# Gated cross-attention with LoRA experts: transposed input from the host, centred weights, and a folded down projection

## The diff under test

The host hands over x and the context twice, by tokens and transposed (`x_dim`, `ctx_dim`), with weights and tables laid out as the tiles are, and takes the output in tile order. Raw transposed x is split into high and low parts and goes straight into the query projection. The mean over the 512 values is taken out of the weights instead (`centre_wq`, and `centre_down` for the down projection), and the row factor is applied to the logits inside `minima`. The down projection is a sum in one bank: centred down weights times raw x, plus `wod` (output weights times centred down weights, made once on the chip) times the attention output; the row factor of the second norm enters in `final`. Only the first row of a batch is still normalised and turned, for the router. The raw context is projected to keys and values in one product with tokens on the partitions; rotation and scaling follow, and only the keys are turned back. x has three buffers, keys, values and query scratch two each. The fixed order on all engines is new; the logits of head i+1 stand ahead of the transposes of head i, now also into the next chunk.

```diff
+def kernel(**inputs):
...
+    x = _np.asarray(inputs["x"]).reshape(N, T, P, D)
+    ctx = _np.asarray(inputs["ctx_1024"]).reshape(B, NG, KT, P, D)
+    give("in_x_tok_dram", x.transpose(0, 2, 1, 3))
+    give("in_x_dim_dram", x.reshape(N, CH, KC, P).transpose(0, 3, 2, 1))
+    give("in_ctx_tok_dram", ctx.transpose(0, 3, 1, 2, 4))
+    give("in_ctx_dim_dram", ctx.reshape(B, NG, GK, KC, P).transpose(0, 4, 1, 3, 2))
...
 @block.gpsimd
-            def xn(c, cc, half, reuse):
-                hold(pool, "ln1_scales", c * 6 + half * 3 + 3)
-                for t in range(half * T // 2, (half + 1) * T // 2):
-                    if reuse:
-                        hold(pool, "ty_full", (c - 2) * T + t + 1)
-                    pool.tensor_scalar(norm[:, t, :], xb[cc][:, t, :], nm1[:, t:t + 1], rs1[:, t:t + 1],
-                                       ALU.add, ALU.mult).then_inc(s["xn_ready"], 1)
...
+            def x_low(c, home, ks):
+                for k in ks:
+                    pool.wait_ge(s["x_hi"], 4 * c + k + 1)
+                    pool.tensor_tensor(xT[home][1][:, k, :], xraw[:, k, :], xT[home][0][:, k, :].bitcast(F32), ALU.subtract)\
+                        .then_inc(s["x_done"], 1)
...
 @block.vector
+            def centre_wq(f):
+                dve.wait_ge(s["mq_full"], f + 1)
+                for k in range(KC):
+                    dve.scalar_tensor_tensor(out=raw_q[:, f, k, :], in0=raw_q[:, f, k, :], scalar=rms1[:, k:k + 1],
+                                             in1=lg[:, f * 512:f * 512 + GK], op0=ALU.mult, op1=ALU.subtract)\
+                        .then_inc(s["wc_ok"], 1)
...
+            def centre_down():
+                dve.wait_ge(s["mdn_full"], 1)
+                dve.tensor_tensor(wd32[:, :, :], raw_dn,
+                                  db[:, 0:ER].rearrange("p (o n) -> p o n", o=1).to_broadcast([P, KC, ER]), ALU.subtract)\
+                    .then_inc(s["wd_ok"], 1)
...
+                def minima(i):
+                    c, h = divmod(i, NH)
+                    if h == 0:
+                        dve.wait_ge(s["bias_ok"], c // 2 + 1)
+                    if i < 2:
+                        dve.wait_ge(s["wq_ok"], 4 * i + 4)
+                    else:
+                        dve.wait_ge(s["tp_full"], 2 * i - 2)
+                    for qt in range(T):
+                        if h == 0 and qt % 2 == 0:
+                            dve.wait_ge(s["rs_ok"], 2 * c + qt // 2 + 1)
+                        dve.wait_ge(s["lg_full"], 2 * i + qt // 2 + 1)
+                        dve.tensor_tensor_reduce(probs[:, i % 2, qt, :], lg[:, qt * GK:(qt + 1) * GK], bias[:, c // 2 % 2, :],
+                                                 rs1[:, c % 2, qt:qt + 1], 3.4e38, ALU.add, ALU.min,
+                                                 lmin[:, i % 2, qt:qt + 1]).then_inc(s["lg_min"], 1)
...
+            def final(c, t):
+                x2 = xb[c % RING][:, t, :]
+                dve.wait_ge(s["up_full"], 4 * c + t + 1)
+                dve.wait_ge(s["aff_ready"], 4 * c + t + 1)
+                dve.scalar_tensor_tensor(out=x2, in0=up_bank(c, t)[:, :], scalar=ln2s[:, c % 2, 1, t:t + 1], in1=x2,
+                                         op0=ALU.mult, op1=ALU.add).then_inc(s["fin_done"], 1)
...
 @block.tensor
-            def turn_norm(t, full):
-                for k in range(KC):
-                    last = turn(tbank[t % 2][:, k * P:(k + 1) * P], norm[:, t, k * P:(k + 1) * P])
-                last.then_inc(s[full], 1)
-            def tx(n, between=None):
-                for t in range(T):
-                    if t == 2 and between:
-                        between()
-                    if t >= 2:
-                        pe.wait_ge(s["tx_done"], n * T + t - 1)
-                    pe.wait_ge(s["xn_ready"], n * T + t + 1)
-                    turn_norm(t, "tx_full")
-            def ty(c, between=None, batch=None):
-                for t in range(T):
-                    if t == 2 and between:
-                        between()
-                    if t == 2 and batch is not None:
-                        router(batch, c)
-                    if t < 2:
-                        pe.wait_ge(s["fin_done"], c * T + T)
-                    else:
-                        pe.wait_ge(s["ty_done"], c * T + t - 1)
-                    pe.wait_ge(s["y_ready"], c * T + t + 1)
-                    turn_norm(t, "ty_full")
...
-            def down(c, batch=None):
-                pe.wait_ge(s["ty_done"], (c + 1) * T)
-                if batch is not None:
-                    pe.wait_ge(s["rt_read"], batch + 1)
-                product(qbank[:, :], lambda p, k: wdn[p][:, k, :], lambda q, k: xT[q][:, k, :], KC)\
-                    .then_inc(s["dn_full"], 1)
...
+            def wq_mean(f):
+                pe.wait_ge(s["q_in" + str(f)], 16)
+                sums(lg[:, f * 512:f * 512 + GK], lambda k: rms_mean[:, k:k + 1].to_broadcast([P, P]),
+                     lambda k: raw_q[:, f, k, :]).then_inc(s["mq_full"], 1)
+
+            def down_mean():
+                pe.wait_ge(s["dn_in"], 16)
+                sums(db[:, 0:ER], lambda k: ones[:, :], lambda k: raw_dn[:, k, :]).then_inc(s["mdn_full"], 1)
+
+            def out_down():
+
+                pe.wait_ge(s["wot_in"], 16)
+                pe.wait_ge(s["wd_ok"], 1)
+                for h in range(NH):
+                    last = sums(ob[:, h * ER:(h + 1) * ER], lambda k: raw_o[:, k, h * HD:(h + 1) * HD], lambda k: wd32[:, k, :])
+                last.then_inc(s["wod_full"], 1)
+
+            def q_proj(c, h, home):
+                n = 4 * c + h
+                if h == 0:
+                    pe.wait_ge(s["wq_ok"], 4)
+                elif n == 2:
+                    pe.wait_ge(s["wq_ok"], 8)
+                for k in range(KC):
+                    if h == 0:
+                        pe.wait_ge(s["x_done"], 4 * c + k + 1)
+                    for j, (p, q) in enumerate(((0, 0), (0, 1), (1, 0))):
+                        last = pe.matmul(q_bank(n)[:, :], wq[p][:, k, h * HD:(h + 1) * HD], xT[home][q][:, k, :],
+                                         start=(k == 0 and j == 0), stop=(k == KC - 1 and j == 2), skip_group_check=True)
+                last.then_inc(s["q_full"], 1)
...
+            def keys_values(u):
+                pe.wait_ge(s["wkv_ok"], KC)
+                pe.wait_ge(s["c_done"], 2 * u + 2)
+                for kt in range(KT):
+                    product(db[:, kt * GK:(kt + 1) * GK], lambda p, k: cT[p][:, k, kt * P:(kt + 1) * P],
+                            lambda q, k: wkv[q][:, k, :], KC).then_inc(s["kv_full"], 1)
+
+            def turn_keys(u):
+                pe.wait_ge(s["k_sum"], u + 1)
+                for kt in range(KT):
+                    last = turn((enc if u == 0 else ob)[:, kt * P:(kt + 1) * P], k_rot[:, kt, :])
+                last.then_inc(s["kt_full"], 1)
...
+            def down_x(c, home):
+                product(db[:, :], lambda p, k: wdn[p][:, k, :], lambda q, k: xT[home][q][:, k, :], KC, stop=False)\
+                    .then_inc(s["dx_full"], 1)
+
+            def down_e(c):
+                product(db[:, :], lambda p, h: wod[p][:, h, :], lambda q, h: eT[q][:, (4 * c + h) % HEADS, :], NH, start=False)\
+                    .then_inc(s["dn_full"], 1)
...
+                    logits(i + 1)
+                    turn_probs(i)
+                    if first:
+                        q_read(2)
+                        q_proj(0, 3, 0)
+                    else:
+                        pe.wait_ge(s["pv_done"], i)
+                        pe.wait_ge(s["wod_ok"], 1)
+                        down_e(c - 1)
+                    weigh(i)
+                    if first:
+                        pe.wait_ge(s["v_done"], 2)
+                        pe.wait_ge(s["k_sum"], 1)
+                        down_mean()
+                    else:
+                        pe.wait_ge(s["wo_ok"], NH)
+                        if c >= 2:
+                            pe.wait_ge(s["fin_done"], 4 * (c - 1))
+                        out_proj(c - 1, 0)
+                        q_read(n)
+                        out_proj(c - 1, 1)
+
+                    logits(i + 2)
+                    turn_probs(i + 1)
+                    if not last:
+                        if first:
+                            q_read(3)
+                        else:
+                            pe.wait_ge(s["res_done"], 4 * (c - 1) + 2)
+                        q_proj(c + 1, 0, (c + 1) % 2)
+                    if odd:
+                        turn_first(c // 2)
+                    weigh(i + 1)
+                    if odd:
+                        router(c // 2)
+                    elif not first:
+                        pe.wait_ge(s["res_done"], 4 * (c - 1) + 1)
+                        out_proj(c - 1, 2)
+
+                    logits(i + 3)
+                    turn_probs(i + 2)
+                    if odd:
```

(202 more changed lines are left out.)

2017 lines of the change are left out of this document (962 added, 1055 removed).

## The computation

```python
x = x + tanh(g_xattn[0]) * attn(layernorm(x), ctx, mask)
x = x + tanh(g_ffn[0]) * ffn(layernorm(x))

def attn(x, mem, mask):                      # 4 query heads of 128, one key/value head, 1024 keys
    xn, mn = rmsnorm(x, rms_scale), rmsnorm(mem, rms_scale)
    q, (k, v) = xn @ q_w, mn @ kv_w
    q, k = rope(q) * 128 ** -0.5, rope(k)
    p = softmax(where(mask, q @ k.T, -2.4e38))
    return (p @ v) @ out_w                   # summed over heads

def ffn(x):                                  # 8 experts of rank 16
    gates = softmax(top2(x[:, 0, :] @ router_w.T))          # one choice for a batch
    return x + sum_e gates[e] * (x @ lora_down[e].T) @ lora_up[e].T
```

## Baseline

| | before |
|---|---|
| time, median of 3 | 499.62 us (499.3 to 499.81) |
| profiled execution: its own time, its span | 499.47 us, 497.7 us |
| busy: TensorE, VectorE, ACT, POOL | 425.3, 350.4, 255.2, 239.9 us |
| mean granted TensorE clock | 0.971 |
| chain that ended last | TensorE 48%, VectorE 12%, ACT 10%, issue 7%, POOL 6%, DMA 3% |
| HBM read, written | 15.88 MB, 8.39 MB |

### Its profile

The page is one execution under the profiler, slowest core; times in us unless marked ns, Lnnn a source line. Parts: engine busy times, 40 slices in busy tenths (PEclk is TensorE's granted clock), DMA queues, the critical chain, the costliest instruction groups (busy, mean ns, idle before and its releaser), DMA issues.

```text
span 497.7 us, 7773 instructions
## 1 busy us (share of the span) xinstructions
PE 425.3 (85%) x2285; PEld 350.6 (70%) x2285; DVE 350.4 (70%) x859; ACT 255.2 (51%) x596; POOL 239.9 (48%) x494
## 2 busy tenths in 40 slices
PE   0167858998999989999999899989999999978863
PEld 0156746787788778877878778877878788866642
DVE  1645567678968788588877886679777976767332
ACT  1334546447654665556635765456544764474130
POOL 2430344347636474457544663377353762544240
PEclk9996959999999999999999999999999999999979
DMA  7470000011040201020041102020301002002002
GB/s 213 155 205 2 0 1 1 1 43 42 2 152 4 81 2 73 13 86 1 20 132 44 43 1 87 1 85 1 125 27 52 35 1 86 0 1 77 9 3 90
DMA packets 18033, 24.85 MB, mean 50 GB/s; under 512 B 5424, under 2 KB 7480, under 8 KB 17856
## 3 DMA queue, kind: packets, MB, share of 16 engines
q1 hardware_dynamic: 17920, 24.27, 15.0%
q0 software_dynamic: 64, 0.00, 0.0%
HBM read 15.88 MB, written 8.39 MB: 49 GB/s over the span
## 4 chain that ended last, share of the span: by engine, by line
PE 48%; DVE 12%; ACT 10%; issue 7%; POOL 6%; DMA 3%; SPq 0%; DVEq 0%; POOLq 0%; ACTq 0%
PE tp L1200 16%; PE bank L1200 13%; PE lg L1200 9%; ACT probs L579 4%; PE enc L1332 3%; PE bank L1205 3%; DMA probs<-in_ctx_dram 3%; DVE xT_l L778 2%; ACT pT_h L550 2%; PE tp L1205 2%; DVE probs L837 2%; ACT xT_h L550 2%; PE enc L1200 2%; DVE st L786 1%; ACT norm L591 1%
## 5 line engine op out<-in xcount | busy, mean ns | idle before, releaser
L386 POOL TENSOR_SCALAR probs<-probs,lrec 128x256 f32<-128x256 f32 x128 | 58.8, 477 | 77.2 <-DVE lrec L843 71.2
L579 ACT ACTIVATE probs<-probs,lmin 128x256 f32<-128x256 f32 x128 | 63.7, 500 | 47.8 <-DVE lmin L837 47.8
L1205 PE MATMUL bank<-ident,norm 128*128 128x128 f32 x256 | 39.1, 288 | 25.3 <-POOL norm L376 16.6
L778 DVE TENSOR_TENSOR xT_l<-bank,xT_h 128x512 fp32r<-128x512 f32 x64 | 42.4, 685 | 18.8 <-ACT xT_h L550 18.5
L1205 PEld LDWEIGHTS bank<-ident,norm 128*128 128x128 f32 x256 | 29.5, 146 | 34.6 <-issue 18.9
L837 DVE CUSTOM_DVE_ANT_0 probs<-lg,bias 128x256 f32<-128x256 f32 x128 | 47.0, 420 | 8.1 <-PE lg L1200 7.4
L1200 PE MATMUL tp<-wo_h,eT_h 128*128 128x512 f32 x128 | 51.1, 399 | 1.5 <-DVE eT_l L778 1.5
L550 ACT ACTIVATE xT_h<-bank 128x512 fp32r<-128x512 f32 x64 | 36.7, 594 | 29.5 <-PE bank L1205 29.5
L438 POOL TENSOR_TENSOR q_sin<-q_swap,qtab 128x512 f32<-128x512 f32 x25 | 32.3, 1292 | 39.2 <-ACT q_swap L566 39.2
L1200 PE MATMUL tp<-wo_l,eT_h 128*128 128x512 f32 x128 | 50.5, 395 | 0.0
L1200 PE MATMUL tp<-wo_h,eT_l 128*128 128x512 f32 x128 | 50.5, 394 | 0.0
(11 more groups left out here) (179 smaller groups left out, 1181.7 us busy)
## 6 DMA issues: line engine op xcount, KB each, us to landing
x<-in_x_dram SPq DMA_DIRECT2D x16, 512.0 KB, 3.7
out_dram<-x SPq DMA_DIRECT2D x8, 1024.0 KB, 4.6
probs<-in_ctx_dram SPq DMA_DIRECT2D x4, 512.0 KB
qtab<-in_q_table_dram SPq DMA_DIRECT2D x1, 1024.0 KB, 7.9
ktab<-in_k_table_dram SPq DMA_DIRECT2D x4, 256.0 KB
norm<-in_L_xattn_out_w_dram SPq DMA_DIRECT2D x1, 1024.0 KB, 5.9
x<-in_L_xattn_kv_w_dram SPq DMA_DIRECT2D x1, 512.0 KB, 9.8
x<-in_L_ffn_lora_down_dram SPq DMA_DIRECT2D x1, 256.0 KB, 6.8
```

The lines of the kernel that those rows point to most:

```text
L386: pool.tensor_scalar(p, p, lrec[:, h * T + qt:h * T + qt + 1], 1.0, ALU.mult, ALU.mult)\
L579: act.activation(p, p, ACT.Exp, bias=lmin[:, i:i + 1], scale=-1.0, accum_out=lsum[:, i:i + 1]).then_inc(s["ex_done"], 1)
L778: dve.tensor_tensor(dst, src, high.bitcast(F32), ALU.subtract).then_inc(s[done], inc)
L1205: return pe.transpose(dst, src, ident[0:n, 0:n])
```

## Timing with the edit

Change in run time: +16.5%.

| | before | changed |
|---|---|---|
| time, median | 499.72 us (499.3 to 500.5) | 583.11 us (579.43 to 583.8) |
| ratio, 95% interval | | 1.1652 (1.160 to 1.1704) |
| span of the profiled execution | 497.7 us | 582.1 us |
| TensorE busy; matmuls and transposes | 425.3 us; 2285 | 456.5 us; 2112 |
| mean granted clock | 0.971 | 0.862 |

A forecast was written before the change was run, and what follows sets the result against it. TensorE was taken to bound the kernel, busy 306.13 of 320 us in the middle. Middle, start and end gave 499.6 - 10 - 13 - 9 = 467 us, taken as 465 for fewer handshakes; range 446 to 485.

The forecast's parts named there:

- TensorE bounds the kernel, and each chunk has a little less to do: Each chunk of the middle: 3.8 us of transposes go, 2.8 of matmuls come, context 0.4 less; net 1.4, 10 in all.
- I expect the 14 us of idle time in the middle to stay: In the middle, TensorE is busy 306.13 of 320 us; its 14 us of idle time were to stay under the change.
- The way to the other side: In each chunk, strict order and single buffers may make TensorE wait some 6 us more, giving 512 us; slower 0.09.
- The start would save 13 us: Before the first projection: half the query weights, one transposed chunk, no statistics; 18 us saved, less 5 for mean and folding products.
- The end would save 9 us: After the last attention output: down and up run before the last two output tiles, shortening the closing chain by about 9 us.

The follow-up runs named there:

- the kernel that took 505.5 us: The changed kernel with five orders changed on POOL, VectorE and TensorE, logits still ahead of the transposes: 505.5 us, ratio 1.0102 to the kernel before.

## Review

### Why the prediction was wrong

The main cause of the slowdown is the fixed order of work in the redesigned engine programs. TensorE's work at full clock fell from 417.0 to 402.6 us, but it waited 53.1 us longer, and its granted clock fell behind the waits, which cost another 45.7 us. Six moves in the order, with no arithmetic taken away (two in POOL's program, two groups of VectorE's sums, the router's row, and the logits behind the transposes), took the changed kernel from 583.1 to 496.8 us, 0.4% under the kernel before (ratio 0.9957, 0.9925 to 0.999), with the same work (402.4 us).

Below, the middle is the six chunks of 512 tokens from the first weighted values of chunk 1 to those of chunk 7; the start and the end are what lies on either side.

- **TensorE bounds the kernel, and each chunk has a little less to do (foretold: 1.4 us a chunk, 10 us in all).** The direction held, and the size was under-rated: work fell by 14.4 us over the span and by 19.2 us in the middle. About 3 us of the latter is one context projection that moved into the start, which leaves 2.7 us a chunk (this measure also counts the tail of each short burst of transposes). The middle of the kernel with all six moves is 21 us shorter than before's, those 3 us among them.
- **"I expect the 14 us of idle time in the middle to stay".** This is the step that failed. Idle time there rose from 13.8 to 55.9 us. It was carried over from a different order: the old idle time was small because the old order fitted, and with the six moves it is 10.8 us in the new design too. The largest single wait, 5.07 us in each of seven chunks, could be read in the diff: POOL had to make the next chunk's norm scale before it scaled head 3's probabilities, and that scale hangs on a statistic that VectorE takes only behind TensorE's next query projection. With that one row moved the kernel took 563.5 us; the wait went from 37.2 to 1.2 us in all, and three quarters of it came back as waits for the final sums and for the query's bank, which other moves then removed.
- **The clock had no term in the sum.** The forecast priced matmuls at 0.23 us, their distance at full clock. In the middle of the kernel before, the granted clock was 1.00; in the changed kernel it fell to half (1.2 of 2.4 GHz) behind the waits, and the low clock cost 34.6 us there. A wait of 3.01 us was followed by a projection of 4.6 us in place of 3.07, one of 1.57 us was not. The Trainium skill, page "TensorE: Matmul & The Clock Gate", section "HAM oscillation — how this bites in real kernels", describes such a kernel, whose every loop turn waits (there for DMA) and then starts at the low clock. This trace agrees for waits on other engines: behind each of the seven waits of 5.07 us the clock was at half, and ahead of three of them it had been at full. With 18 useless matmuls put in each of these waits, the mean clock rose from 0.862 to 0.898 and more, and the cost of the low clock fell from 54.0 to 41.8 us.
- **The way to the other side was named: five engines in strict order, with single buffers for logits and turned probabilities, 6 us of waiting more in each chunk, 512 us, with a chance of 0.09.** The strict order was right; the single logits buffer was not: TensorE waited for it 2.6 us, once, in the first chunk. And the size was off, above all because the clock was left out. A chunk in the middle took 9.6 us longer: 7.0 us of waiting and 5.8 us of low clock, less 3.2 us of work. With the start and the end that made 583 us.
- **The start would save 13 us.** It did not. The first weighted values come 7.4 us earlier (60.9 against 68.2 us), but TensorE then waits 14.0 us in one piece in the first chunk, and chunk 1 is reached 17.3 us later than before (10.7 us more idle time, 8.4 us more low clock, 1.9 us less work). What sets this is open: loading the next context earlier shortened that wait, splitting the output weights later as well removed it, and neither gained time.
- **The end would save 9 us.** From the last weighted values to the close it took 32.0 us, against 37.9: 5.9 us.
- **The logits were passed over, as the kernel before had them ahead too.** In the redesign they cost 31 us: put back behind the transposes alone, the kernel took 551.6 us. They stood ahead of a chain of 11.07 us from head 2's transposes to a sum that TensorE needed and delayed it by 1.44 us. In chunks 2 and 4 the wait for that sum went from 1.57 to 3.01 us, with the clock at half behind the longer one, 3 us a chunk; in the odd chunks, where TensorE's wait for the router's row shrank too (2.84 to 1.43 us), the move gave 5 to 8 us. With the other waits mended the same move was worth 7 to 9 us. So its price is that of the waits that it feeds.

### What to carry to other kernels

When a change rewrites the order of engines that hand work to each other in fixed programs, don't carry the old idle time over. Take, for each of TensorE's waits, the instruction that ends it, and look at what stands ahead of that instruction in its own engine's program: an item there that hangs on something TensorE makes later is a loop, and is paid again in every chunk, 5.07 us each here. Price a wait of TensorE that the old order did not have at up to twice its length, for the clock behind it: here 53.1 us more of waiting came with 45.7 us of low clock. Put short products where the waits are, not ahead of the transposes that start the longest chain.

### What the runs showed of the hardware

A wait of 1.44 us more cost 3.0 us in a chunk, because the half clock came with the longer one. The length of one wait does not settle what the clock does, though: at the start of the changed kernel a wait of 4.51 us (its end at 14.83 us) was followed by 6 us at full clock, and in the kernel that took 505.5 us one of 1.02 us (its end at 417.94) by 3 us at half. What decides between them is not shown.

The clock rose from 0.862 to between 0.898 and 0.918 when TensorE was given 32 us of useless work in its waits, which took no time (576.2 to 587.9 us, against 579.4 to 583.8).

The changed kernel spent 161 us at the half clock, which would cost 80 us had TensorE been busy throughout; it cost 54 us, since TensorE was idle for a third of it. Time at the low clock is no measure of its price until it is multiplied by the busy share.
